# A fused graph kernel, last sample: first hop product by quarters of the attention into four other PSUM banks, last hop in four banks, closing sums and statistics tile by tile

**Trace summary.** How to read it: one execution, slowest core, us unless ns; L and a number is a source line. 1 busy time by engine, 2 the same in 40 slices (tenths; PEclk the granted TensorE clock), 3 DMA queues, 4 the chain that set the end, 5 groups by cost and what they waited for, 6 DMA issues and landing times.

```text
span 842.6 us, 15326 instructions
## 1 busy us (share of the span) xinstructions
PE 806.0 (96%) x5632; PEld 749.3 (89%) x5632; DVE 716.1 (85%) x1795; ACT 531.6 (63%) x1005; POOL 181.7 (22%) x156
## 2 busy tenths in 40 slices
PE   6879999999999999999999999999999999999985
PEld 5778999989899998989999898999989899998974
DVE  5895998989899898989989898998989899897664
ACT  3556467585756759575675957567595756759252
POOL 1410122121222212122221212222121222312100
PEclk9989999999999999999999999999999999999978
DMA  6460614407071350807135070613407071200001
GB/s 188 128 116 13 108 44 87 89 24 141 14 127 51 78 98 21 143 14 127 50 75 101 18 147 14 123 53 86 92 16 148 14 125 52 64 14 13 13 1 50
DMA packets 150571, 60.66 MB, mean 72 GB/s; under 512 B 119264, under 2 KB 137824, under 8 KB 150496
## 3 DMA queue, kind: packets, MB, share of 16 engines
q1 hardware_dynamic: 148640, 57.59, 32.2%
q10 hardware_dynamic: 1856, 2.10, 0.8%
HBM read 51.26 MB, written 8.42 MB: 71 GB/s over the span
## 4 chain that ended last, share of the span: by engine, by line
PE 62%; ACT 22%; POOL 6%; DVE 5%; issue 3%; DMA 1%; ACTq 0%; SPq 0%; POOLq 0%; DVEq 0%
PE ps L1170 57%; POOL square_sum L464 5%; ACT expo L596 5%; ACT hid_hi L628 4%; ACT hid L630 4%; ACT square L641 3%; ACT expo L601 3%; PE ps L1247 2%; ACT att_hi L607 2%; PE ps L1272 2%; DMA x_sb<-in_x_dram 1%; PE ps L1291 1%; ACT z L620 1%; DVE square L855 1%; DVE resid L937 0%
## 5 line engine op out<-in xcount | busy, mean ns | idle before, releaser
L1170 PE MATMUL ps<-node_hi,inc 128*128 128x256 f32 (+1 forms) x496 | 80.6, 284 | 2.9 <-ACT node_hi L646 2.9
L473 POOL TENSOR_TENSOR rstd<-var_eps,minus_half 128x4 f32<-128x4 f32 x16 | 24.0, 1500 | 261.8 <-DVE var_eps L927 261.8
L1170 PE MATMUL ps<-node_lo,inc 128*128 128x256 f32 x496 | 79.1, 282 | 0.0
L732 DVE TENSOR_TENSOR att_lo<-expo,att_hi 128x512 fp32r<-128x512 f32 x64 | 73.4, 1186 | 4.2 <-ACT att_hi L607 3.7
L580 ACT ACTIVATE incT<-adjT 128x2048 fp32r<-128x2048 f32 x15 | 28.8, 1918 | 71.4 <-issue 71.4
L1170 PEld LDWEIGHTS ps<-node_hi,inc 128*128 128x128 f32 x496 | 68.5, 191 | 3.4 <-ACT node_hi L646 3.2
L1170 PEld LDWEIGHTS ps<-node_lo,inc 128*128 128x128 f32 x496 | 68.1, 190 | 0.0
L1170 PE MATMUL ps<-wk_hi,XT_hi 128*128 128x260 f32 (+1 forms) x256 | 66.6, 342 | 0.9 <-DVE XT_lo L732 0.9
L1170 PE MATMUL ps<-wk_hi,XT_lo 128*128 128x260 f32 (+1 forms) x256 | 66.9, 343 | 0.0
L1170 PE MATMUL ps<-wk_lo,XT_hi 128*128 128x260 f32 (+1 forms) x256 | 66.3, 341 | 0.0
L544 ACT ACTIVATE edge_hi<-ps,Be 128x256 fp32r<-128x256 f32 x128 | 51.8, 471 | 20.5 <-PE ps L1170 11.7
(11 more groups left out here) (157 smaller groups left out, 2361.2 us busy)
## 6 DMA issues: line engine op xcount, KB each, us to landing
adj_sb<-in_adj_dram SPq DMA_DIRECT2D x16, 1024.0 KB, 5.2
adj_blocks<-in_adj_dram SPq DMA_DIRECT2D x56, 256.0 KB, 6.2
x_sb<-in_x_dram SPq DMA_DIRECT2D x16, 512.0 KB, 6.5
out_dram<-out_sb SPq DMA_DIRECT2D x16, 512.0 KB, 3.2
square<-in_adj_dram SPq DMA_DIRECT2D x16, 256.0 KB, 5.0
square_sum<-Dn_rows SPq DMA_DIRECT2D x16, 256.0 KB, 3.2
adjT<-in_L_gnn_W_dram ACTq DMA_DIRECT2D x2, 512.0 KB, 6.8
Dn_rows<-Dn_turned SPq DMA_DIRECT2D x64, 0.5 KB
```

The lines of the kernel that those rows point to most:

```text
L732: eng.tensor_tensor(dst, src, high.bitcast(f32), ALU.subtract).then_inc(done, 1)
L1170: last = eng.matmul(dst[:, 0:width], stationary, moving, start=(n == 0), stop=(n == len(terms) - 1))
```

**Starting point.**

- time, median of 3: 842.5 us (842.47 to 844.63)
- profiled execution: time, span: 844.35 us, 842.6 us
- granted TensorE clock, mean over the span: 0.983
- PE busy: 806.0 us (96%)
- PE weight loads busy: 749.3 us (89%)
- DVE busy: 716.1 us (85%)
- ACT busy: 531.6 us (63%)
- POOL busy: 181.7 us (22%)

**Task.**

```python
x = _layernorm(x + _L0_gnn_ref(x, adj, ...))        # X of the kernel
# layer 1
Xw = X @ Wv + bv
sj = Xw @ aw[:d, 0]
si = Xw @ aw[d:, 0]
e = leaky_relu(sj[:, None, :] + si[:, :, None] + ab[0], negative_slope=0.2)
alpha_matrix = A * jnp.exp(e)
transition = alpha_matrix / (jnp.sum(alpha_matrix, axis=-1, keepdims=True) + 1e-12)
H = jnp.zeros(X.shape[:-1] + (d,))
Xk = X
for k in range(3):
    H = H + Xk @ Wk[k] + bk[k]
    Xk = jnp.einsum('bij,bjd->bid', transition, Xk)
x = _layernorm(x + jax.nn.relu(H))
```

**Modification.** For the last sample (r = B - 1) only, save for the order of one product of the sample before: the first hop goes to banks 4 to 7, those of z2, and runs by quarter j of the attention instead of by output tile, so that the matmuls of a quarter can go once it is split; z10's quarter 3 comes behind it. ScalarE goes quarter by quarter. The copy of X is left out for this sample (`kept_X`), and the sums and statistics of the sample before come ahead of z2's low part on VectorE. The last hop takes one bank for each output tile (0 to 3), its tiles 0 and 1 begun with the high parts. `finish` sums, adds and takes statistics tile by tile. Of the last hop of sample B - 2, tile 1 moves from body(B - 2), where it stood ahead of the second scatter product of the hypergraph layer, to body(B - 1), behind it.

```diff
--- before.py
+++ after.py
@@ -197,14 +197,23 @@
         SI_BANK = 3
         SQ_BANK, SQ_COL = 7, D + 8
         Z10_BANKS = [2, 0, 1, 3]
-        Z10_LAST_BANKS = [2, 0, 1, 4]
-        def z10_banks(r):
-            return Z10_LAST_BANKS if isinstance(r, int) and r == B - 1 else Z10_BANKS
+        def hop1_bank(r):
+            return 4 if r == B - 1 else 0
+        def hop2_tile(r, t):
+            return ps[:, t, 0:D] if r == B - 1 else half(6, t)
+        def hop2_count(r, t):
+            return 2 * r + (t + 1 if r == B - 1 else t // 2 + 1)
 
         def z0_of(r):
 
-            return resid if isinstance(r, int) and r == B - 1 else z0
+            return resid if r == B - 1 else z0
+        def kept_X(r):
+            return X if r == B - 1 else X_kept
 
         def half(bank0, t):
 
@@ -617,7 +626,7 @@
                 eng.wait_ge(z10_psum, 4 * r + t + 1)
                 if t == 0:
                     wait(eng, hop_lo_ready, 4 * r)
-                eng.activation(z1[:, t, :], ps[:, z10_banks(r)[t], 0:D], ACT.Copy).then_inc(z1_ready, 1)
+                eng.activation(z1[:, t, :], ps[:, Z10_BANKS[t], 0:D], ACT.Copy).then_inc(z1_ready, 1)
 
             def hidden(s):
 
@@ -676,48 +685,63 @@
 
             def body(r, last_hop, first_layer, prepare):
                 s = r + 1
+                if not first_layer:
+                    last_body(r)
+                    return
                 normalise_X(r)
-                if first_layer:
-                    split_edges(s, 0)
+                split_edges(s, 0)
                 split_XT(r)
-                if first_layer:
-                    split_turn(s)
+                split_turn(s)
                 split_z2(r)
                 leaky(r, 0)
                 leaky(r, 1)
                 exponential(r, 0)
                 exponential(r, 1)
-                if first_layer:
-                    hidden(s)
+                hidden(s)
                 leaky(r, 2)
                 leaky(r, 3)
                 exponential(r, 2)
                 exponential(r, 3)
-                if first_layer:
-                    squares(s, (0, 1))
+                squares(s, (0, 1))
                 split_attention(r, 0)
                 copy_z1(r, 0)
                 split_attention(r, 1)
                 copy_z1(r, 1)
-                if first_layer:
-                    squares(s, (2, 3))
+                squares(s, (2, 3))
                 split_attention(r, 2)
                 split_attention(r, 3)
                 copy_z1(r, 2)
-                if last_hop and first_layer:
+                if last_hop:
                     normalise_out(r - 1)
                 copy_z1(r, 3)
                 keep_X(r)
-                if first_layer:
-                    split_y(s)
+                split_y(s)
                 split_hop(r)
-                if last_hop and not first_layer:
-                    normalise_out(r - 1)
-                if first_layer:
-                    split_edges(s, 1)
+                split_edges(s, 1)
                 if prepare:
                     split_x(s + 1)
                     sign_incidence(s + 1)
+            def last_body(r):
+                normalise_X(r)
+                split_XT(r)
+                split_z2(r)
+                leaky(r, 0)
+                exponential(r, 0)
+                leaky(r, 1)
+                exponential(r, 1)
+                split_attention(r, 0)
+                leaky(r, 2)
+                exponential(r, 2)
+                split_attention(r, 1)
+                leaky(r, 3)
+                exponential(r, 3)
+                split_attention(r, 2)
+                split_attention(r, 3)
+                for t in range(NT):
+                    copy_z1(r, t)
+                split_hop(r)
+                normalise_out(r - 1)
 
             def finish(r):
                 normalise_out(r, (0, 1))
@@ -980,17 +1004,20 @@
                 if not isinstance(r, int) or 0 < r < B - 1:
                     eng.wait_ge(out_ready, 4 * (r - 1) + t + 1)
                 eng.wait_ge(z1_ready, 4 * r + t + 1)
-                eng.tensor_tensor(z0_of(r)[:, t, :], ps[:, z10_banks(r)[t], D:2 * D], bk_row[:, :], ALU.add).then_inc(z0_ready, 1)
+                eng.tensor_tensor(z0_of(r)[:, t, :], ps[:, Z10_BANKS[t], D:2 * D], bk_row[:, :], ALU.add).then_inc(z0_ready, 1)
 
             def first_hop(r):
 
                 eng.wait_ge(hop1_psum, 4 * (r + 1))
-                eng.tensor_scalar(row_sum[:, :], ps[:, 0:NT, D], ROW_EPS, None, ALU.add).then_inc(rows_summed, 1)
+                bank = hop1_bank(r)
+                eng.tensor_scalar(row_sum[:, :], ps[:, bank:bank + NT, D], ROW_EPS, None, ALU.add).then_inc(rows_summed, 1)
                 eng.wait_ge(rows_summed, r + 1)
                 eng.reciprocal(row_inv[:, :], row_sum[:, :]).then_inc(row_inv_ready, 1)
                 eng.wait_ge(row_inv_ready, r + 1)
                 for t in range(NT):
-                    eng.scalar_tensor_tensor(z1[:, t, :], ps[:, t, 0:D], row_inv[:, t:t + 1], z1[:, t, :],
+                    if r == B - 1:
+                        eng.wait_ge(z1_ready, 4 * r + t + 1)
+                    eng.scalar_tensor_tensor(z1[:, t, :], ps[:, bank + t, 0:D], row_inv[:, t:t + 1], z1[:, t, :],
                                              ALU.mult, ALU.add).then_inc(hop_ready, 1)
                 for t in range(NT):
                     eng.wait_ge(hop_hi_ready, 4 * r + t + 1)
@@ -999,8 +1026,8 @@
             def last_hop_sum(r, tiles=range(NT)):
 
                 for t in tiles:
-                    eng.wait_ge(hop2_psum, 2 * r + t // 2 + 1)
-                    eng.scalar_tensor_tensor(z0_of(r)[:, t, :], half(6, t), row_inv[:, t:t + 1], z0_of(r)[:, t, :],
+                    eng.wait_ge(hop2_psum, hop2_count(r, t))
+                    eng.scalar_tensor_tensor(z0_of(r)[:, t, :], hop2_tile(r, t), row_inv[:, t:t + 1], z0_of(r)[:, t, :],
                                              ALU.mult, ALU.add).then_inc(hop2_added, 1)
 
             def normalise_out(r, tiles):
@@ -1013,8 +1040,9 @@
             def last_relu(r, tiles=slice(0, NT)):
 
                 eng.wait_ge(hop2_added, 4 * r + tiles.stop)
-                eng.wait_ge(X_copied, r + 1)
-                eng.scalar_tensor_tensor(z0_of(r)[:, tiles, :], z0_of(r)[:, tiles, :], 0.0, X_kept[:, tiles, :],
+                if r < B - 1:
+                    eng.wait_ge(X_copied, r + 1)
+                eng.scalar_tensor_tensor(z0_of(r)[:, tiles, :], z0_of(r)[:, tiles, :], 0.0, kept_X(r)[:, tiles, :],
                                          ALU.max, ALU.add).then_inc(relu_added, 1)
 
             def last_stats(r, tiles=range(NT), relus=1):
@@ -1061,26 +1089,26 @@
 
             def body(r, last_hop, first_layer, prepare):
                 s = r + 1
+                if not first_layer:
+                    last_body(r)
+                    return
                 normalise_X(r)
-                if first_layer:
-                    edges(s)
+                edges(s)
                 if last_hop:
                     last_hop_sum(r - 1)
                 XT_low(r)
                 if last_hop:
                     last_relu(r - 1)
-                if first_layer:
-                    scale_mixT(s)
-                    turn_low(s)
+                scale_mixT(s)
+                turn_low(s)
                 z2_low(r)
-                if last_hop and first_layer:
+                if last_hop:
                     last_stats(r - 1)
                 weigh_attention(r, 0)
-                if last_hop and first_layer:
+                if last_hop:
                     last_moments(r - 1)
                 weigh_attention(r, 1)
-                if first_layer:
-                    hidden_low(s)
+                hidden_low(s)
                 weigh_attention(r, 2)
                 weigh_attention(r, 3)
                 if prepare:
@@ -1089,41 +1117,52 @@
                 attention_low(r, 1)
                 if prepare:
                     turn_blocks(s + 1, 1)
-                if not first_layer:
-                    shift_z0(r, 0)
-                    shift_z0(r, 1)
                 attention_low(r, 2)
                 attention_low(r, 3)
-                for t in range(0 if first_layer else 2, NT):
+                for t in range(NT):
                     shift_z0(r, t)
-                if last_hop and not first_layer:
-                    last_stats(r - 1)
-                    last_moments(r - 1)
-                if first_layer:
-                    hidden_norm(s)
+                hidden_norm(s)
                 if prepare:
                     turn_blocks(s + 1, 2)
                     turn_blocks(s + 1, 3)
-                if first_layer:
-                    hidden_out(s)
+                hidden_out(s)
                 first_hop(r)
-                if first_layer:
-                    edges2(s)
+                edges2(s)
                 if prepare:
                     make_incidence(s + 1)
                     x_low(s + 1)
```

(105 more changed lines are left out.)

**Forecast.** In the last 45 us the chain through ScalarE, the two hop products and VectorE's tail was taken to bound; 1.4 + 0.9 + 5.7 - 0.9 + 1.3 + 0.3 = 8.7 us saved gave 833.8 us, range 831.0 to 837.0.

**Effect.** Change in run time: -1.1%.

The changed kernel takes 833.29 us (median of 4, 832.38 to 833.81) against 842.49 us: ratio 0.9885, 95% interval 0.9871 to 0.9898. That is 9.2 us less by the medians, and 8.6 to 10.9 us by the interval. The profiled executions lie at opposite edges of their groups (844.35 and 832.38 us), so the two traces differ by 12.0 us of span, which is more than the medians do.

The account below looks back on a forecast made before the run.

Parts of the forecast that it names:

- the main term: First leaky to end of the first hop, 14.8 us before: by columns 5.7 us less, 0.9 us back.
- The forecast's end of the hop at 9.1 us: First hop by columns: TensorE starts after 2.8 us, follows ScalarE's 1.7 us per quarter; quarter 3 ends near 9.1 us.
- The clock: z2 product, at 0.54 of 2.4 GHz before: may stay fast, up to 2 us more; 0.9 us for an even chance.
- The moved tile: Tile 1 of the sample before's last hop leaves the scatter product's way: X 1.43 us earlier, 1.4 us counted.
- ScalarE's split of z2 would bind next: At z2, gain from the faster product is at most 2 us, since ScalarE's z2 split soon binds.
- The last hop: 8.3 us from its first matmul before; 5.8 us at full clock, 6.3 to 7.5 with split waits; 1.3 us gained.
- The tail: Tail by tiles: VectorE, at about 1.35 us per tile, becomes the later one; 0.3 us gained.
- The way to the other side: Gappy column product drops the clock to 1.2 GHz for both hops and z10, about 845 us; slower 0.02.

Follow-up runs that it names:

- the kernel with the columns alone: The changed kernel with tile 1 put back, the last hop as plain products tile by tile, closing sums and statistics by halves: 836.30 us, ratio 0.993.

**Why the prediction was right.**

The forecast was 833.8 us, from 8.7 us of savings; the kernel takes 833.3 us, 9.2 us less than before. The direction, the size and the main term were right. Some terms were off, and that the sum came within 0.5 us is partly luck: by the traces of the two profiled executions the terms come to 10.6 us and not 8.7, and the medians lie 9.2 us apart.

**The main cause** is that the last sample's first hop no longer waits for the whole attention and for the banks of z1 and z0. It starts when the first quarter is split, 3.3 us after the first leaky instead of 7.3 us, and then follows ScalarE. With this part alone (the order by quarters, the hop by columns in z2's banks, the copy of X gone, VectorE's work in the new order) the kernel took 836.3 us against 842.2 us: 5.9 us of the 9.7 us that the whole change gives by its ratio. A part of these 5.9 us is the clock, which was 1.00 from X to the last matmul in the trace of that kernel. What the order is worth by itself is read from two traces with the clock at 1.00 in all these stages, that of the kernel before with matmuls that nobody reads in its idle time and that of the changed kernel: 3.6 us up to the end of the hop (13.4 to 9.8 us), less 0.8 us behind it.

The forecast read this rightly, but too large: from the first leaky 5.7 us less to the end of the hop and 0.9 us back behind it. The traces give 4.94 and 0.83 us. TensorE was to start 2.8 us after the first leaky and then to get a quarter every 1.7 us; it started after 3.3 us and a quarter took ScalarE 1.76 us. Leaky and exp of one quarter now follow each other, and exp started 0.70 to 0.74 us after its leaky, where two leakies in a row took 1.15 us before. The forecast's end of the hop at 9.1 us is also 0.2 us less than its own terms give (2.8, three quarters of 1.7 and 12 matmuls of 0.12 us).

How much each half gives is known in part. With ScalarE and VectorE in the old order and the hop still by columns in z2's banks, the hop began 5.2 us after the first leaky, and the kernel took 835.5 us, 2.2 us of the gain gone. The clock fell in that hop, so that the 2.2 us are wait and clock together. The reverse, ScalarE by quarters with the hop by output tile, was not run, and the banks were not told apart from the columns.

**The clock** was counted as a possible gain at z2 (0.9 us for an even chance of up to 2 us), named in the first hop without a size of its own, and taken as a part of the term for the last hop. It is a cause in its own right. In the last sample of the trace of before TensorE ran at a granted clock of 0.50, 1.2 instead of 2.4 GHz, in three stretches, each behind idle time: 1.86 us ahead of the transposes of X, during which it fell, 3.2 us ahead of the first hop, 1.44 us ahead of the last. In the trace of the changed kernel the longest such wait ahead of a matmul is 1.03 us, and from X to the last matmul the clock was 1.00. With nothing but fillers, matmuls that nobody reads, put in the idle time of the kernel before, it took 838.9 us against 842.2 us, and its trace shows a clock of 1.00: 3.4 us by the ratio (1.9 to 4.7) is what the clock alone costs. That is about a third of the gain, and between a fifth and a half by the interval. The rest, from 838.9 to 833.3 us, is order, and the traces of the kernel with fillers and of the changed one give it stage by stage: 1.4 us for the earlier X, 13.4 to 9.8 us up to the end of the first hop, 0.8 us back, 6.85 to 6.12 us in the last hop and 0.4 us in the tail, together 5.3 us.

The Trainium skill, "TensorE: Matmul & The Clock Gate", section "Back-to-back issue gap", puts the isolated distance of two matmuls at N / 1.2 ns at the low clock and N / 2.4 + 2.5 ns at the full one; for 256 columns that is an estimate of 213 and 109 ns. The traces agree at the low clock (0.21 us) and show 0.12 us at the full one, where each matmul has its own weight load; there the measurement decides. The Trainium skill, same page, section "Loop structure matters more than you think", says that long DMA waits between matmuls let the clock fall, and that dense matmul work keeps it up. Here the waits were for ScalarE and VectorE and not for a DMA, and with the fillers in them the clock stayed at 1.00.

**The moved tile** was put at 1.4 us plus 0.9 us for an even chance of a full clock at z2. By trace X came 1.44 us earlier. (Twelve such matmuls take 1.44 us, since each four start 0.48 us after the four ahead; the 0.64 us that the forecast named for four includes an overlap.) In timed runs the move alone gave 2.9 us, and the rest of the change without it took 835.9 us, 3.3 us by the ratios less gain. Both are above 2.3 us, but their intervals hold it, so whether the chance of a fall at z2 was set too low stays open. From X to the first leaky the traces gave 2.42 us, more than the forecast's most of 2. That ScalarE's split of z2 would bind next was not so: once z2 was quick, VectorE, with the sums and statistics of the sample before (799.48 to 802.67 us in its trace), came last ahead of the scores. It cost next to nothing: from X to the first leaky took 8.32 us with these in front and 8.26 us in the kernel with only the tile moved, where they come later.

**The last hop** was put at 1.3 us and came out at 2.2 us in the traces, from 8.33 to 6.12 us. That term was mis-sized on the cautious side: waits for the splits were to hold it at 6.3 to 7.5 us, and beginning two tiles with the high parts hid them nearly whole (48 matmuls at 0.12 us are 5.8 us). Of the 2.2 us, 1.5 us is the clock, which the kernel with fillers also had (6.85 us), and 0.7 us the order. As plain products in the same banks the last hop took 6.50 us. In the timed runs these orders in the last hop and the tail gave 0.5 us together, which is within the intervals.

**The tail** was put at 0.3 us and measured 0.41 us in the traces, for the reason given: VectorE needs 1.3 us for a tile, TensorE 1.4 us, and tiles 0 and 1 arrive together.

**The way to the other side** did not occur. The loss was to come from gaps in the first hop by columns, with the clock low in both hops. The gaps were only 0.2 to 0.3 us long, behind a first wait of 0.6 us; 845 us would have needed the clock to fall in both hops. With ScalarE in the old order and a wait of 2.5 us the clock did fall in the hop, for some 3.4 us, and even then the kernel took 835.5 us against 842.7 us beside it.

What stays open: why the clock falls after the same wait in one execution and not in another. With the tile put back, and in the kernel with the columns alone, TensorE waited 1.87 and 1.86 us for X in the same program; z2 then ran at 1.2 GHz in the first trace and at 2.4 in the second.

**What to carry to other kernels.**

Where a pipeline drains and only one stage's work is left, look for the first moment at which the next product could start, and order the producer, the product's loop and its banks by that. Here ScalarE's old order alone took 2.2 us of the gain back. Count a wait of TensorE there twice, once for itself and once for the lower clock of the matmuls behind it, and weigh the second by how many executions show it. To learn what the clock alone is worth, fill the idle time with matmuls that nobody reads and change nothing else.

**What the runs showed of the hardware.**

- Behind a wait of 1.9 us for X, the transposes and a wait of 1.0 us, the clock fell in one of two traces of the same code; in the trace of before it had fallen already during the transposes. Behind 3.2 us of idle time it had fallen in both traces of the old order without fillers, and behind 1.4 us in one of these two.
- The Trainium skill, "TensorE: Matmul & The Clock Gate", section "What's actually happening", says that the number of matmuls at the low clock varies from run to run of one kernel. The executions bear it out by their mean clocks: the kernel before had 0.983 to 0.987, with spans from 839.1 to 842.9 us.
- The two profiled executions differ by 12.0 us of span, the medians by 9.2 us, and 1.37 us of the 12.0 lies ahead of the first changed instruction.
